# Routing weights spread once per token group instead of by a selector matmul in every expert step

## The diff under test

The routed channels are put into another order on the host: a chunk holds 8 channels of each of the 16 experts, in the order of the experts, instead of 128 consecutive channels. So the weight that row p of a chunk needs is that of expert p // 8, in every routed chunk alike. VectorE writes the group's 16 weights out eight times each (`cw_rows`, 128 x 512), four transposes on TensorE turn them, ScalarE copies the whole bank to `cwT` (128 rows, float32, not split), and `hid` is `gated` * `cwT` of the group, both in SBUF. The selector matmul, its PSUM bank and its semaphore go; the selector matrix leaves the weights in memory (768 columns per chunk instead of 896). Three waits move: VectorE waits for `cwT` in the first step of a group, ScalarE's write of `hh_hi` waits for the down matmuls two steps back, and the write of `cw_rows`, now one buffer for all groups, waits for the transposes of the group before.

```diff
-WT = 2 * KD * P + D + P
-WSPLIT = WT - P
-SELP = 2 * E
+WT = 2 * KD * P + D
+PER = P // E
+ROUTED = E * I // P
...
-            cw_hi = sb("cw_hi", [P, NT, E], F32R, early)
-            cw_rows = sb("cw_rows", [P, NT, SELP], at=early)
-            cwT = sb("cwT", [SELP, NT * P], F32R, early)
+            cw_rows = sb("cw_rows", [P, TG, E, PER], at=early)
+            cwT = sb("cwT", [P, NT * P], at=early)
...
-                    mm = nc.tensor.transpose(R_PS[0:SELP, cols(b)], cw_rows[:, TG * g + b, :], ident[:])
+                    mm = nc.tensor.transpose(R_PS[:, cols(b)], cw_rows[:, b].rearrange("p e r -> p (e r)"), ident[:])
...
-                if first and j == 0:
-                    pe.wait_ge(cwT_ready, g + 1)
-                if not shared(s, last):
-                    if not first or s >= 1:
-                        pe.wait_ge(hid_ready, weighed(i, s, last))
-                    nc.tensor.matmul(CW_PS[:], wm[0][j][0:SELP, WSPLIT:WT], cwT[:, group_of(g)],
-                                     start=True, stop=True).then_inc(c_done, 1)
...
-                nc.scalar.activation(cwT[:, group_of(g)], R_PS[0:SELP, :], copy).then_inc(cwT_ready, 1)
+                nc.scalar.activation(cwT[:, group_of(g)], R_PS[:], copy).then_inc(cwT_ready, 1)
...
+                if not first or s >= 2:
+                    act.wait_ge(d_done, n - 1)
                 if shared(s, last):
                     act.wait_ge(gated_ready, n + 1)
-                    act.wait_ge(d_done, n - 1)
...
-                nc.gpsimd.tensor_tensor(wm[1][j][:], raw_m[:, j, 0:WSPLIT], wm[0][j][:, 0:WSPLIT].bitcast(F32),
+                nc.gpsimd.tensor_tensor(wm[1][j][:], raw_m[:, j, :], wm[0][j][:].bitcast(F32),
...
-                link(nc.vector.tensor_copy(cw_hi[:, ts, :], cw[:, ts, :]))
-                nc.vector.tensor_copy(cw_rows[:, ts, 0:E], cw_hi[:, ts, :].bitcast(F32))
-                nc.vector.tensor_tensor(cw_rows[:, ts, E:SELP], cw[:, ts, :], cw_hi[:, ts, :].bitcast(F32),
-                                        ALU.subtract).then_inc(cw_ready, 1)
+                if g:
+                    dve.wait_ge(cw_T, g)
+                nc.vector.tensor_copy(cw_rows[:], cw[:, ts, :].rearrange("p t (e o) -> p t e o", o=1).to_broadcast(
+                    [P, TG, E, PER])).then_inc(cw_ready, 1)
...
-                    dve.wait_ge(c_done, weighed(i, s, last) + 1)
-                    nc.vector.tensor_tensor(hid[:, par, :], CW_PS[:], gated[:, par, :], ALU.mult).then_inc(hid_ready, 1)
+                    if first and j == 0:
+                        dve.wait_ge(cwT_ready, g + 1)
+                    nc.vector.tensor_tensor(hid[:, par, :], cwT[:, group_of(g)], gated[:, par, :], ALU.mult).then_inc(hid_ready, 1)
...
+    def spread(w):
+        return w.reshape(E, ROUTED, PER, D).transpose(1, 0, 2, 3).reshape(E * I, D)
+    wg = flat(spread(a["L0_ffn_eg_w"]), a["L0_ffn_sg_w"])
+    wu = flat(spread(a["L0_ffn_eu_w"]), a["L0_ffn_su_w"])
+    wd = flat(spread(a["L0_ffn_ed_w"].transpose(0, 2, 1)), a["L0_ffn_sd_w"].T)
```

More of the change, by code:

```diff
@@ L35 @@
 ROOT_SCALE = 2.0 ** -16
-assert NT == B and H % 2 == 0 and CT == JB * BODIES and KD == 2 and E * I % P == 0 and SHARED <= JB
+assert E * PER == P and PER * ROUTED == I and NT == B and H % 2 == 0 and CT == JB * BODIES and KD == 2 and E * I % P == 0 and SHARED <= JB
 PRODUCTS = ((0, 0), (0, 1), (1, 0))
@@ L110, in decoder_layer @@
             early = second.enter_context(ExitStack())
-            wm = [[sb(f"wm_{part}{j}", [P, w], F32R, early) for j in range(JB_EARLY)] for part, w in (("hi", WT), ("lo", WSPLIT))]
+            wm = [[sb(f"wm_{part}{j}", [P, w], F32R, early) for j in range(JB_EARLY)] for part, w in (("hi", WT), ("lo", WT))]
             logitT = sb("logitT", [E, N], at=early)
@@ L119, in decoder_layer @@
             cw = sb("cw", [P, NT, E], at=early)
-            cw_hi = sb("cw_hi", [P, NT, E], F32R, early)
-            cw_rows = sb("cw_rows", [P, NT, SELP], at=early)
-            cwT = sb("cwT", [SELP, NT * P], F32R, early)
+            cw_rows = sb("cw_rows", [P, TG, E, PER], at=early)
+            cwT = sb("cwT", [P, NT * P], at=early)
         with ExitStack() as third:
-            for part, w in enumerate((WT, WSPLIT)):
+            for part, w in enumerate((WT, WT)):
                 wm[part] += [sb(f"wm_{('hi', 'lo')[part]}{j}", [P, w], F32R, third) for j in range(JB_EARLY, JB)]
@@ L134, in decoder_layer @@
         PREP_PS = (bank[2:4], bank[0:2], bank[4:6], bank[6:8])
-        G_PS, ACC_PS, U_PS, CW_PS, R_PS = bank[0:2], bank[2:4], bank[4:6], bank[6], bank[7]
+        G_PS, ACC_PS, U_PS, R_PS = bank[0:2], bank[2:4], bank[4:6], bank[7]
         def sems(*names):
@@ L161, in decoder_layer @@
             "squared", "scale_ready", "logit_sbuf", "logit_T", "gate_split", "logit_done", "centred", "lexp_done", "cw_ready", "cw_T", "cwT_ready", "x_outer")
-        wm_hi_ready, wm_ready, g_done, u_done, c_done, d_done, d_half = sems(
-            "wm_hi_ready", "wm_ready", "g_done", "u_done", "c_done", "d_done", "d_half")
+        wm_hi_ready, wm_ready, g_done, u_done, d_done, d_half = sems(
+            "wm_hi_ready", "wm_ready", "g_done", "u_done", "d_done", "d_half")
         silu_ready, gated_ready, hid_ready, hh_hi, hh_lo, acc_added, final_ready, last_scaled, applied = sems(
@@ L1207, in flat @@
         return np.concatenate([routed, shared, np.zeros((pad, D), f32)], axis=0)
-    wg = flat(a["L0_ffn_eg_w"].reshape(E * I, D), a["L0_ffn_sg_w"])
-    wu = flat(a["L0_ffn_eu_w"].reshape(E * I, D), a["L0_ffn_su_w"])
-    wd = flat(a["L0_ffn_ed_w"].transpose(0, 2, 1).reshape(E * I, D), a["L0_ffn_sd_w"].T)
-    channel = np.arange(E * I)
-    sel = np.zeros((P, CT * P), f32)
-    sel[channel // I, channel] = 1.0
-    sel[E + channel // I, channel] = 1.0
+    def spread(w):
[3 more added lines that the diff above has]
+    wd = flat(spread(a["L0_ffn_ed_w"].transpose(0, 2, 1)), a["L0_ffn_sd_w"].T)
     moe = np.concatenate([chunks(wg.T, 0, CT * P).reshape(P, KD, CT, P).transpose(0, 2, 1, 3).reshape(P, CT, KD * P),
                           chunks(wu.T, 0, CT * P).reshape(P, KD, CT, P).transpose(0, 2, 1, 3).reshape(P, CT, KD * P),
-                          wd.reshape(CT, P, D).transpose(1, 0, 2),
-                          sel.reshape(P, CT, P)], axis=2)
+                          wd.reshape(CT, P, D).transpose(1, 0, 2)], axis=2)
     moe_p = np.zeros((BODIES + 1, P, JB, WT), f32)
```

## What the kernel has to compute

```python
logits = t @ gate_w.T
probs = jax.nn.softmax(logits, axis=-1)
topv, topi = jax.lax.top_k(probs, K)                       # K = 6 of E = 16
topv = topv / jnp.sum(topv, axis=-1, keepdims=True)
cw = jnp.zeros((T, E), t.dtype).at[jnp.arange(T)[:, None], topi].add(topv)
g = jnp.einsum('td,eid->eti', t, eg_w)
u = jnp.einsum('td,eid->eti', t, eu_w)
hh = jax.nn.silu(g) * u
routed = jnp.einsum('eti,edi,te->td', hh, ed_w, cw)
shared = jax.nn.silu(t @ sg_w.T) * (t @ su_w.T) @ sd_w.T
out = x + (routed + shared).reshape(b, s, d)
```

## The kernel as it stood

| what | value |
|---|---|
| time, median of 3 runs | 1078.34 us (1073.06, 1078.34, 1082.67) |
| profiled execution, span from first to last instruction | 1071.2 us |
| busy over the span | PE 97%, PEld 83%, DVE 57%, ACT 39%, POOL 15% |
| chain that ended last | PE 91%, DVE 5%, ACT 2% |
| share of that chain: gate, up, down and projections (L284) / selector (L515) | 72% / 3% |
| first body, 600 to 620 us | PE 20.00, DVE 13.61, ACT 8.88, POOL 2.53 of 20 us; clock 1.00 |
| middle, 700 to 800 us | PE 99.55, DVE 49.10, ACT 29.64, POOL 9.16 of 100 us; clock 1.00 |
| last body, 1000 to 1050 us | PE 49.59, DVE 30.45, ACT 15.32 of 50 us; clock 1.00 |

### Its profile

How to read it: one execution, slowest core, us unless ns; L and a number is a source line. 1 busy time by engine, 2 the same in 40 slices (tenths; PEclk the granted TensorE clock), 3 DMA queues, 4 the chain that set the end, 5 groups by cost and what they waited for, 6 DMA issues and landing times.

```text
span 1071.2 us, 16905 instructions
## 1 busy us (share of the span) xinstructions
PE 1037.6 (97%) x6320; PEld 885.0 (83%) x6320; DVE 610.4 (57%) x1741; ACT 416.6 (39%) x1060; POOL 164.5 (15%) x136
## 2 busy tenths in 40 slices
PE   5979999999999999999999999999999999999996
PEld 3669999999999999999998777777777777778875
DVE  6665656556565655656567765544545454545456
ACT  2477343343534334352465554322322242233233
POOL 0002112221221222122131200200210030012000
PEclk9989999999999999999999999999999999999998
DMA  8000000000000000000000200200020001000011
GB/s 302 20 11 20 21 10 21 20 20 10 20 20 10 20 20 20 10 10 1 2 1 1 87 1 1 87 1 1 1 86 0 0 17 68 0 0 1 1 40 39
DMA packets 10681, 27.22 MB, mean 25 GB/s; under 512 B 1297, under 2 KB 3730, under 8 KB 10002
## 3 DMA queue, kind: packets, MB, share of 16 engines
q1 hardware_dynamic: 10642, 26.70, 6.8%
HBM read 24.60 MB, written 2.10 MB: 25 GB/s over the span
## 4 chain that ended last, share of the span: by engine, by line
PE 91%; DVE 5%; ACT 2%; issue 1%; DMA 0%; POOL 0%; SPq 0%; DVEq 0%; ACTq 0%
PE bank L284 72%; PE bank L352 5%; PE bank L433 5%; PE bank L515 3%; PE bank L359 3%; PE bank L297 2%; DVE hh_lo L1115 1%; PE bank L299 1%; DVE stats L873 1%; DVE xs L1093 0%; DMA w_row<-in_aw 0%; DVE hT_lo L930 0%; DVE xs L916 0%; PE bank L316 0%; ACT prob L635 0%
## 5 line engine op out<-in xcount | busy, mean ns | idle before, releaser
L635 ACT ACTIVATE prob<-prob,nbias 128x128 f32<-128x128 f32 x256 | 99.7, 391 | 190.3 <-DVE nbias L979 190.2
L284 PE MATMUL bank<-hT_hi,wm_hi 128*128 128x512 f32 x400 | 158.9, 397 | 0.4 <-ACT silu L724 0.4
L284 PE MATMUL bank<-hT_hi,wm_lo 128*128 128x512 f32 x400 | 157.8, 394 | 0.0
L284 PE MATMUL bank<-hT_lo,wm_hi 128*128 128x512 f32 x400 | 157.4, 393 | 0.0
L1101 DVE TENSOR_TENSOR gated<-bank,silu 128x512 f32<-128x512 f32 x100 | 68.9, 689 | 122.3 <-PE bank L284 113.7
L737 ACT ACTIVATE hh_hi<-hid 128x512 fp32r<-128x512 f32 x88 | 55.6, 632 | 210.8 <-DVE hid L1111 210.8
L789 POOL TENSOR_TENSOR prob<-prob,rinv 128x512 f32<-128x512 f32 x64 | 66.6, 1041 | 383.1 <-DVE rinv L991 383.1
L284 PE MATMUL bank<-wm_hi,hh_hi 128*128 128x256 f32 x400 | 121.9, 305 | 2.0 <-DVE hh_lo L1115 1.9
L284 PE MATMUL bank<-wm_lo,hh_hi 128*128 128x256 f32 x400 | 112.8, 282 | 0.0
L284 PE MATMUL bank<-wm_hi,hh_lo 128*128 128x256 f32 x400 | 112.7, 282 | 0.0
L284 PE MATMUL bank<-hT_hi,w_qk_hi 128*128 128x512 f32 x256 | 111.2, 434 | 0.0
(11 more groups left out here) (142 smaller groups left out, 2233.6 us busy)
## 6 DMA issues: line engine op xcount, KB each, us to landing
raw_m<-in_w_moe SPq DMA_DIRECT2D x5, 2240.0 KB, 8.3
raw_qk<-in_w_att SPq DMA_DIRECT2D x16, 256.0 KB, 3.0
ctx_sb<-in_ctxT SPq DMA_DIRECT2D x4, 512.0 KB, 8.4
xT_sb<-in_xT SPq DMA_DIRECT2D x4, 512.0 KB, 8.9
raw_v<-in_w_att SPq DMA_DIRECT2D x8, 256.0 KB, 3.0
raw_o<-in_w_att SPq DMA_DIRECT2D x8, 256.0 KB, 3.0
out_x<-xn SPq DMA_DIRECT2D x3, 512.0 KB, 2.9
out_x<-xn SPq DMA_DIRECT2D x2, 256.0 KB, 2.2
```

The costliest lines, as they stand in the source:

```text
L284: mm = nc.tensor.matmul(out_ap, stat(a), mov(b), start=first and n == 0, stop=last and n == total - 1, **kw)
L635: ins = nc.scalar.activation(prob[:, b, :], prob[:, b, :], ACT.Exp, bias=nbias[:, b:b + 1], scale=SCALE, accum_out=rowsum[:, b:b + 1])
```

## On the chip

New time over old: 0.9492, so faster.

The kernel takes 1023.47 us (median of 4 runs, 1023.07 to 1023.73) after 1078.34 (median of 4, 1073.06 to 1082.67): a ratio of 0.9492, 95% interval 0.9452 to 0.9532, faster. The profiled spans fall from 1071.2 to 1021.7 us, by 49.5. The two differences are not the same, 54.9 and 49.5, because executions come at levels some 5 us apart (13 more of the kernel before lay at 1072.8 to 1073.5, 1078.2 to 1079.1 and 1082.1 to 1082.4), and in the eight traces, which show two of these levels, that difference lies ahead of the change: the first gate matmul starts at 570.1 to 570.5 us in four and at 575.8 to 575.9 in the others.

What follows compares the result with a forecast made beforehand. TensorE was taken to bound the expert stage (99.55 of 100 us busy): 88 selector steps at 0.64 us give 56 us, give-backs leave about 48, so 1078 - 48 = 1030. Predicted 1029 us, 8 in 10 between 1017 and 1042.

Steps and rivals of the forecast that it cites:

- 0.64 us a step forecast: Middle loop: each of 88 routed steps, 4.82 us long, loses 0.64 us without its 32-row selector matmul, 56 us in all.
- the change of shape: Routed steps: removed with the 32-row matmul; the step difference of 0.67 us exceeds the matmul's 0.492 us record.
- The first body was to give back 3 to 4 us: First body: shorter steps meet VectorE's routing chain, busy 13.61 of 20 us; 1 us per group, 3 to 4 in all.
- The step that failed: Last weight split of a body: TensorE waits some 0.5 us longer for VectorE's subtraction beside GpSimd, five times, 2.5 us.
- The last body was to give back 1 us: Last body: its normalisation chain takes back perhaps 1 us.
- The weighting product from two SBUF operands: Expert stage: with both operands in SBUF it may collide with GpSimd more often, costing 1 us.
- The way to the other side: Steps: product slowed beside GpSimd, VectorE and ScalarE chain sets 4.82 us or more; 0.1 more gives 1088 us; slower 0.01.
- The forecast took off 48: Whole kernel: about 48 us left of the 56 us selector gain after the give-backs.
- its losses: Give-backs: 2.5 us at the stalls, 3 to 4 first body, perhaps 1 last body, 1 weighting product.
- Its 1030, stated as 1029: Whole kernel: 1078 less 48 gives 1030 us; the prediction states 1029.

## Looking back

### Why the prediction was right, and where terms of it were not

**The selector matmul was the cause of the result, and its cost was sized nearly rightly: 0.64 us a step forecast, 0.62 measured.** The forecast took it from the kernel before: a step of the middle loop, 4.82 us, less a shared step of the last body without a selector, 4.18. After the change a middle step takes 4.17 to 4.24 us, 0.62 less in the mean; the missing 0.02 are that the steps came down to 4.21 in the mean and not quite to the 4.18 of a shared one. That the matmul was the cause, and not the waits, the bank or the narrower weights that went with it, three runs show: the selector kept with its waits and wide weights but over 128 rows instead of 32 took 34.4 us off the 501.1 of the expert stage by itself; an idle matmul of 32 rows added to the kernel after brought the time back to 0.998 of the kernel before (0.9948 to 1.0012); the same with 128 rows brought 16 us back of the 49.9.

**Why it was worth more than its columns.** The forecast noted that the difference was larger than the matmul's own record of 0.492 us and put it down to the change of shape. The runs split it: 0.21 us a step for 512 more columns, 0.41 for the step from 128 rows to 32 and back. In these timelines, between matmuls of one shape, the next weights load 0.2 us ahead of their matmul, while the one before still runs; at the 32-row matmul and at the next one after it they load only just ahead of their own. The Trainium skill, "TensorEngine Tiling (Array Packing)", section "Key Properties", states that changing the tiling mode drains TensorE; the timelines here fit this, with 0.33 us from the matmul ahead to the selector instead of 0.23, 0.43 from the selector to the next one instead of 0.23, and 0.22 instead of 0.12 to the one after. The same skill, "TensorE: Matmul & The Clock Gate", section "Why this matters for your kernels", says that a single matmul of 32 rows takes the same time as one of 128; between matmuls of 128 rows it does not here, where it adds 0.62 us a step against 0.21, and the measurement decides.

**The first body was to give back 3 to 4 us where shorter steps meet VectorE's routing chain, and gave back 4.6.** Twenty steps at 0.62 would be 12.4 us; it lost 7.8. TensorE's gaps there rose from 0.18 to 3.62 us; the rest lies in the same steps and in those right behind them, which lost 0.14 to 0.37 us more than each gap. Only part of it was the routing chain. The two waits for `silu`, 1.35 and 0.39 us, stood behind ScalarE's table loads: with these left out both went. VectorE's own chain was next in line, for the body then took 100.55 us instead of 100.76, with a wait of 0.41 us behind the routing and longer ones behind VectorE's scaling of the stream. With the scaling left out the body took 99.08, with neither 98.20. This is VectorE's side in the kernel after (timeline; start us, us), with almost no gap between 603.41 and the end of `hh_lo`, on which TensorE then waits; `hid` takes 1.28 us instead of 0.69 beside an addition of GpSimd that starts at 605.63:

```profile
604.41 1.14 DVE L956 TENSOR_SCALAR xn<-xs,rstd 128x256 f32<-128x256 f32 x4
605.47 0.69 DVE L1094 TENSOR_TENSOR gated<-bank,silu 128x512 f32<-128x512 f32 x1
606.19 1.28 DVE L1105 TENSOR_TENSOR hid<-cwT,gated 128x512 f32<-128x512 f32 x1
607.40 1.27 DVE L1086 TENSOR_TENSOR xs<-bank,xs 128x512 f32<-128x512 f32 x2
608.60 0.68 DVE L1109 TENSOR_TENSOR hh_lo<-hid,hh_hi 128x512 fp32r<-128x512 f32 x1
...
609.41 0.36 PE L283 MATMUL bank<-wm_hi,hh_hi 128*128 128x256 f32 x1 [0.60 <-DVE hh_lo L1109]
```

**The step that failed: the stall beside GpSimd was to grow by 0.5 us in each of five bodies.** At the stall VectorE's subtraction `hh_lo` runs beside GpSimd's split of a body's last weights (its subtraction `wm_lo`), takes longer, and TensorE's down matmuls wait for it. There are four such places, not five: the second step of the three middle bodies and the third of the last. In the middle bodies the stall went away: 1.34 us of gaps before, none after. The forecast kept the order of the two instructions and moved only TensorE. But VectorE's additions to the stream, which run ahead of `hh_lo`, wait for the down matmuls, and these came 0.62 us later behind the selector (in the kernel before VectorE sat idle 0.56 us for them in the last of these bodies); without it `hh_lo` starts 0.38 us ahead of GpSimd's split instead of 0.1 behind it. Then it takes 0.68 us and not 2.3, and GpSimd pays 0.2 us that nobody waits for. The idle matmul of 32 rows in its place brought the old order back in two of these bodies (GpSimd 0.20 us ahead, `hh_lo` 2.20 us); one of 128 rows left `hh_lo` ahead, by 0.16. In the last body the forecast's step came true in part: there VectorE's additions and ScalarE's high part, which GpSimd's split waits for, both waited for TensorE and both started at 931.38 us, the order stayed, and TensorE's wait grew from 0.37 to 0.69 us. The Trainium skill, "SBUF — State Buffer", section "Who interferes with whom", states that a VectorE instruction with two SBUF inputs contends with a GpSimd instruction that reads SBUF, and that the order of issue decides which of them blocks; the two orders agree.

**The last body was to give back 1 us.** It lost 3.53 us where eight routed steps at 0.62 would be 4.96, so 1.4; 1.0 of that are TensorE's waits for `silu` and `hh_lo`, 0.8 us before and 1.8 after, and 0.3 of this 1.0 is the stall just named.

**The weighting product from two SBUF operands was to cost 1 us beside GpSimd; in the middle it cost nothing, at the end of the first body about 0.5 by estimate.** Its mean rose from 691 to 739 ns and single ones took 1.1 to 1.28 us, but in the middle TensorE had no gap. At the end of the first body it took 1.24 us during GpSimd's split, and TensorE's wait for `hh_lo` there is 0.68 us, 0.17 before; the estimate is the difference of these two. Two of 1.28 us stand ahead of the first body's waits of 0.60. No run put the old product back alone, so its share in these waits is not shown. The way to the other side, that this chain would set the steps, would have shown as gaps of TensorE in the middle; there are none.

**The sum.** 88 x 0.62 = 54.6 us, with 1.4 more where the stall went, less 4.6 in the first body and 1.4 in the last, is 50.0; measured from the first gate matmul on 49.9. The last three terms are differences from the same measurement, so that they add up proves nothing; what the traces and runs behind each show is above. The forecast took off 48, and that this is so close is in part luck: its selector was 1.7 us too dear in all, and its losses, about 8 us in all, came to 4.7 net. Its 1030, stated as 1029, lies 5.5 to 6.5 us above the measured 1023.47 mainly because it took these 48 from a median of 1078, some 5 us above the 1073.06 of the fastest run, which is close to the profiled span of 1071.2; the part ahead of the first gate matmul, where that difference lies in the traces, is not the change's.

### What to carry to other kernels

A single matmul with few rows in a stream of full ones can cost more than its columns, here 0.62 us against 0.21 at 128 rows: where it can't be taken out, padding it with zero rows is worth trying first (34.4 us of 49.9 here). To size such a term look for a step of the same kernel that lacks it. When a step gets shorter, look again at every pair of instructions that contend, for their order can turn either way.

### What the runs showed of the hardware that was not expected

That 0.41 us of the selector's 0.62 are bought back by 96 rows of zeros; the matmul's record falls from 0.50 to 0.39 us with them. And that the order of `hh_lo` and GpSimd's split, 0.16 us ahead or 0.09 behind, decides on VectorE between an instruction of 0.68 us and one of 2.3.
